# Four products of the first tile without its mask, and a new order of statements and DMAs in a routed feed-forward kernel

## The diff under test

TensorE computes the products of the first tile with experts 0 to 3 in the slot of its router, without asking the bits; where no token chose such an expert, its mask multiplies the product by zero. The low part of x's rows stays on GpSimd, except for the first pair, where VectorE makes it in one instruction. The norms of the router's columns are summed and raised to a power in the first slot, and the first split of a weight moves there too. The order of statements changes on all five queues; the output weights are requested ahead of the next rows of x, x is read again for the sum at the end of a slot, and the store of the router's weights stands between the two stores of the output.

```diff
     SL = SP_ * SW
+    GUESSED = 4
     SA = 256.0
...
 
-            def slot(S_, F, Q, A_, O):
-                ahead = S_.back(-2) if S_ is not None else None
-                if ahead is not None and not (isinstance(ahead.n, int) and ahead.n >= PAIRS):
-                    sp.wait_ge(x_split, S_.done)
+            def load_x(S_, done):
+                ahead = S_.back(-2)
+                if not (isinstance(ahead.n, int) and ahead.n >= PAIRS):
+                    sp.wait_ge(x_split, done)
                     sp.dma_start(x_sb[:, ahead.slot, :, :], rows(x, ahead)).then_inc(x_in[ahead.slot], 16)
+
+            def load_out_weights(Q):
                 if is_first(Q):
...
                         sp.dma_start(wo_raw[:, e, :], wo[e, :, :]).then_inc(wo_in, 16)
+
...
+            def store_out(O, t, done):
+                sp.wait_ge(y_ready[t], done)
+                sp.dma_start(out[bass.ds(O.n * 2 + t, 1), :, :].rearrange("o s c -> (o s) c"),
+                             xo_sb[:, O.slot, t, :]).then_inc(y_stored[O.slot], 16)
+
+            def slot(S_, F, Q, A_, O):
+                def run(step, pair, *more):
+                    if pair is not None:
+                        step(pair, *more)
+
+                s_done, q_done, q_stored, a_before, a_turn, o_done = (
+                    None if p is None else kept(value(p)) for p, value in (
+                        (S_, lambda p: p.done), (Q, lambda p: p.done), (Q, lambda p: 16 * p.done),
+                        (A_, lambda p: p.before), (A_, lambda p: 32 * p.turn), (O, lambda p: p.done)))
+                run(load_out_weights, Q)
+                if S_ is not None:
+                    load_x(S_, s_done)
                 if A_ is not None:
-                    after(sp, y_stored[A_.slot], 32 * A_.turn)
-                    sp.dma_start(xo_sb[:, A_.slot, :, :], rows(x, A_)).then_inc(xo_in[A_.slot], 16)
+                    widen_weights(A_, a_before)
+                if O is not None:
+                    store_out(O, 0, o_done)
+                if Q is not None:
+                    store_weights(Q, q_done, q_stored)
+                if O is not None:
+                    store_out(O, 1, o_done)
                 if A_ is not None:
-                    after(sp, ao_e_ready[1], A_.before)
...
-                if Q is not None:
-                    done, stored = kept(Q.done), kept(16 * Q.done)
-                    sp.wait_ge(weightT_copied, done)
...
-                if O is not None:
-                    for t in range(2):
-                        sp.wait_ge(y_ready[t], O.done)
...
+                    load_x_again(A_, a_turn)
 
...
                                    op=ALU.mult).then_inc(x_was_scaled, 1)
-                pool.wait_ge(x_was_scaled, F.done)
+                pool.wait_ge(x_was_scaled, F.before)
                 pool.tensor_tensor(out=x_lo[:], in0=x_scaled[:], in1=x_hi[:], op=ALU.subtract).then_inc(x_split, 1)
...
             def slot(S_, F, Q, A_, O):
+                if O is not None:
+                    weigh(O, 0)
+                    weigh(O, 1)
                 if S_ is not None:
...
                         first_norms()
-                if O is not None:
-                    weigh(O, 0)
-                    weigh(O, 1)
                 if F is not None:
...
                     size_of_pooled(F)
-                if S_ is not None:
+                if S_ is not None and not is_first(S_):
                     rows_low(S_)
...
             def take_first(Q, t):
+                if is_first(Q) and t == 0:
+                    act.wait_ge(bits_ready, 1)
                 act.wait_ge(expert_ready[t * E], Q.done)
...
 
-                out_weights_high(A_, 0)
                 run(take_first, Q, 0)
...
                     weight_high(1)
+                out_weights_high(A_, 0)
+                run(exp_attention, A_)
                 if is_first(Q):
                     weight_high(4)
-                run(exp_attention, A_)
                 run(pooled_high, F, 0)
...
                 run(weighted_high, O, 1)
+                if is_first(S_):
+                    act.wait_ge(b1_in, 16)
                 if is_first(Q):
                     weight_high(5)
-                if is_first(S_):
-                    act.wait_ge(b1_in, 16)
-                run(copy_p2, A_)
                 if is_first(Q):
                     weight_high(6)
-                run(copy_weights, Q, A_)
                 if is_first(Q):
                     weight_high(7)
+                run(copy_p2, A_)
                 if S_ is not None and not is_first(S_):
                     blocked_positions(S_)
+                if is_first(F):
+                    weight_high(2)
                 run(x_high, S_)
-                if is_first(F):
-                    weight_high(2)
+                run(copy_weights, Q, A_)
                 run(rows_high, S_)
+                run(copy_ao, A_)
+                out_weights_high(A_, 2)
+                run(take_first, Q, 1)
                 if is_first(S_):
...
                     weight_high(0)
-                run(copy_ao, A_)
-                out_weights_high(A_, 2)
-                run(take_first, Q, 1)
                 run(tanh, S_)
+                out_weights_high(A_, 4)
                 run(exp_router, F)
-                out_weights_high(A_, 4)
                 if is_first(S_):
                     blocked_positions(S_)
+                out_weights_high(A_, 6)
                 run(exp_front, S_)
...
                     weight_high(3)
-                out_weights_high(A_, 6)
 
...
                 dve.tensor_tensor(out=sim_sq[:], in0=sim_sb[:], in1=sim_sb[:], op=ALU.mult).then_inc(sim_sq_ready, 1)
+
+            def first_rows_low():
+                dve.wait_ge(x_hi_ready, 1)
+                dve.scalar_tensor_tensor(out=x_lo[:], in0=x_sb[:, 0, :, :], scalar=SX, in1=x_hi[:], op0=ALU.mult,
+                                         op1=ALU.subtract).then_inc(x_split, 1)
 
...
                 run(max_attention, A_)
+                route(Router.inverse_sums)
                 run(take_expert, Q, 0, 1)
-                route(Router.inverse_sums)
-                if is_first(F):
-                    shares_of_all()
-                    sums_of_columns()
-                    weight_low(0)
-                route(Router.shares)
                 if is_first(Q):
                     weight_low(4)
+                run(take_expert, Q, 0, 2)
+                if is_first(F):
+                    shares_of_all()
                 run(pooled_low, F, 0)
-                run(take_expert, Q, 0, 2)
+                route(Router.shares)
                 run(pooled_low, F, 1)
+                out_weights_low(A_, 0)
                 run(take_expert, Q, 0, 3)
-                out_weights_low(A_, 0)
-                if is_first(F):
-                    router_columns()
+                if is_first(F):
                     weight_low(1)
...
                     weight_low(5)
-                run(weighted_low, O, 0)
                 if is_first(Q):
                     weight_low(6)
+                if is_first(F):
+                    router_columns()
+                run(weighted_low, O, 0)
                 run(factors, A_)
...
                 route(Router.norms, Router.guard_norms, Router.inverse_norms)
-                run(take_expert, Q, 0, 6)
                 if is_first(Q):
                     weight_low(7)
+                run(take_expert, Q, 0, 6)
                 route(Router.logit_scales, Router.scale_logits)
                 run(x_low, S_)
-                route(Router.logits)
+                route(Router.logits, Router.differences)
                 if is_first(S_):
...
                 run(take_expert, Q, 0, 7)
-                route(Router.differences, Router.comparisons)
+                if is_first(S_):
+                    first_rows_low()
+                route(Router.comparisons)
                 run(weighted_low, O, 1)
                 run(take_expert, Q, 1, 1)
-                route(Router.gates)
                 out_weights_low(A_, 2)
-                route(Router.two_best)
+                route(Router.gates, Router.two_best)
                 run(add_x, O, 0)
-                route(Router.set_mask, Router.keep_mask, Router.sum_weights)
+                route(Router.set_mask, Router.keep_mask)
                 run(take_expert, Q, 1, 2)
                 run(find_bits, F)
+                route(Router.sum_weights)
+                if is_first(S_):
+                    weight_low(0)
                 run(max_front, S_)
+                run(take_expert, Q, 1, 3)
+                if is_first(S_):
+                    sums_of_columns()
+                out_weights_low(A_, 4)
+                run(take_expert, Q, 1, 4)
+                run(take_expert, Q, 1, 5)
                 if is_first(F):
                     weight_low(2)
-                run(take_expert, Q, 1, 3)
-                run(take_expert, Q, 1, 4)
-                out_weights_low(A_, 4)
```

(123 more changed lines are left out.)

## The computation

```python
attn_in = tanh(einsum('bsd,da->bsa', x, W1) + b1)
scores = einsum('bsa,a->bs', attn_in, v)
p = softmax(where(mask_of_type(itok), scores[:, None, :], -1e30))
h = einsum('bjl,bld->bjd', p, x) / count            # pooled rows
xn, sn = h / norm(h), sim / norm(sim, axis=0)       # column norms of sim
logits = xn @ sn - sigmoid(gates)
mask = relu(logits) > 0                             # or the two best, where none is
w = softmax(where(mask, relu(logits), NEG))
q, k, v = (einsum('tc,ecd,te->td', h, W, mask) for W in (q_proj, k_proj, v_proj))
attn = softmax(causal(q @ k.T / sqrt(128))) @ v
out = x + einsum('td,edc,te->tc', attn, o_proj, mask * w)
```

## Baseline

| what | before |
|---|---|
| median of 3 runs | 1207.18 us (1206.78 to 1208.73) |
| the profiled execution | 1207.36 us, span 1205.5 us |
| TensorE (PE) busy | 1126.9 us, 93% |
| VectorE (DVE) busy | 764.7 us, 63% |
| ScalarE (ACT) busy | 410.5 us, 34% |
| GpSimd (POOL) busy | 391.0 us, 32% |
| mean granted TensorE clock | 0.979 |

### One profiled run, no edit

One profiled execution on the slowest core, in us unless ns is written; L12 is line 12 of the kernel. 1 busy time (PEld: TensorE's weight loads), 2 busy tenths in 40 slices (PEclk: granted clock), 3 DMA queues, 4 the chain that ended last, 5 costly groups with the idle time before them and its releaser, 6 DMA issues.

```text
span 1205.5 us, 23836 instructions
## 1 busy us (share of the span) xinstructions
PE 1126.9 (93%) x8157; PEld 717.0 (59%) x8157; DVE 764.7 (63%) x1807; ACT 410.5 (34%) x975; POOL 391.0 (32%) x356
## 2 busy tenths in 40 slices
PE   3689998999999989899999999999999999989997
PEld 2456665655665656566666666665666666655553
DVE  2867667677556776685775766655654667576542
ACT  3544333343322343343432333322432233332012
POOL 3323332333233323332332333323232323423111
PEclk9799999999999999899999999999999999989998
DMA  6321222112222222022222221122202221211012
GB/s 176 114 89 71 88 80 73 49 67 88 85 87 87 79 79 86 18 93 81 87 87 87 87 79 44 52 87 79 79 17 87 87 73 62 91 70 60 21 71 97
DMA packets 47746, 93.34 MB, mean 77 GB/s; under 512 B 4704, under 2 KB 18016, under 8 KB 43616
## 3 DMA queue, kind: packets, MB, share of 16 engines
q1 hardware_dynamic: 47712, 92.87, 21.9%
HBM read 75.81 MB, written 17.04 MB: 77 GB/s over the span
## 4 chain that ended last, share of the span: by engine, by line
PE 82%; DVE 8%; ACT 3%; issue 3%; POOL 1%; DMA 1%; SPq 1%; DVEq 0%; POOLq 0%
PE ps_out L1169 16%; PE ps_qkv L1109 9%; PE ps_qkv L1110 8%; PE ps_qkv L1111 8%; PE ps_out L1109 6%; PE ps_out L1110 6%; PE ps_out L1111 6%; PE ps_tall L1109 2%; PE ps_tall L1018 2%; PE ps_tall L1110 2%; PE ps_tall L1111 2%; PE ps_front L1028 2%; PE ps_attn L1128 2%; DVE qkv L737 1%; DVE beats L883 1%
## 5 line engine op out<-in xcount | busy, mean ns | idle before, releaser
L438 POOL TENSOR_TENSOR ao_e<-wide_weight,aoT 128x1024 f32<-128x1024 f32 x64 | 151.5, 2386 | 287.0 <-DMA wide_weight<-weight_rows 244.6
L1109 PE MATMUL ps_qkv<-w_hi,pool_hl 128*128 128x384 f16 x676 | 221.6, 328 | 4.6 <-DVE qkv L737 3.7
L1110 PE MATMUL ps_qkv<-w_lo,pool_hl 128*128 128x384 f16 x676 | 221.7, 328 | 0.0
L1111 PE MATMUL ps_qkv<-w_hi,pool_hl 128*128 128x384 f16 x676 | 221.7, 328 | 0.0
L737 DVE SCALAR_TENSOR_TENSOR qkv<-ps_qkv,mask_share,qkv 128x384 f32<-128x384 f32 x224 | 137.2, 612 | 72.0 <-PE ps_qkv L1112 71.7
L737 DVE SCALAR_TENSOR_TENSOR qkv<-ps_out,mask_share,qkv 128x384 f32<-128x384 f32 x160 | 98.2, 614 | 91.6 <-PE ps_out L1112 91.4
L1109 PE MATMUL ps_out<-w_hi,pool_hl 128*128 128x384 f16 x448 | 147.2, 329 | 1.7 <-DVE w_lo L713 1.7
L1111 PE MATMUL ps_out<-w_hi,pool_hl 128*128 128x384 f16 x448 | 147.4, 329 | 0.0
L1110 PE MATMUL ps_out<-w_lo,pool_hl 128*128 128x384 f16 x448 | 147.3, 329 | 0.0
L454 POOL TENSOR_TENSOR sq_half<-pool_sq 128x256 f32<-128x256 f32 x64 | 47.1, 737 | 280.4 <-ACT pool_sq L577 280.4
L526 ACT ACTIVATE qkv<-ps_qkv,mask_share 128x384 f32<-128x384 f32 x64 | 37.2, 581 | 291.3 <-PE ps_qkv L1112 291.2
(11 more groups left out here) (181 smaller groups left out, 2285.5 us busy)
## 6 DMA issues: line engine op xcount, KB each, us to landing
wide_weight<-weight_rows SPq DMA_DIRECT2D x32, 1024.0 KB, 7.3
x_sb<-in_x_dram SPq DMA_DIRECT2D x32, 512.0 KB, 3.4
xo_sb<-in_x_dram SPq DMA_DIRECT2D x32, 512.0 KB, 4.8
out_dram<-xo_sb SPq DMA_DIRECT2D x64, 256.0 KB, 2.0
w_raw<-in_L_ffn_q_proj_dram SPq DMA_DIRECT2D x8, 256.0 KB, 4.2
w_raw<-in_L_ffn_k_proj_dram SPq DMA_DIRECT2D x8, 256.0 KB, 4.7
w_raw<-in_L_ffn_v_proj_dram SPq DMA_DIRECT2D x8, 256.0 KB, 5.2
wo_raw<-in_L_ffn_o_proj_dram SPq DMA_DIRECT2D x8, 256.0 KB, 4.5
```

Source lines behind the costliest of these rows:

```text
L438: pool.tensor_tensor(out=ao_e[:, t, :, :], in0=wide_weight[:, t, :, :], in1=aoT[:, t:t + 1, :].broadcast_to([P, E, S]), op=ALU.mult)\
L1109: pe.matmul(psum, hi[:, c, :], w_hi[:, e, c, :], start=(c == 0), stop=False)
L1110: pe.matmul(psum, hi[:, c, :], w_lo[:, e, c, :], start=False, stop=False)
L1111: pe.matmul(psum, lo[:, c, :], w_hi[:, e, c, :], start=False, stop=(c == NC - 1))
```

## On the chip

The kernel now needs 0.76% less time.

| what | before | after |
|---|---|---|
| median (9 runs each) | 1207.3 us (1203.36 to 1209.95) | 1199.05 us (1193.56 to 1201.76) |
| ratio to before, 95% interval | | 0.9924 (0.9904 to 0.9943) |
| the profiled execution's span | 1205.5 us | 1197.2 us |
| mean granted TensorE clock | 0.979 | 0.987 |

The medians differ by 8.25 us, where 13 us were forecast; the ratio puts the change at 0.76%.

The account below looks back on a forecast made before the run. TensorE was taken to bound the kernel nearly everywhere after the start, so time saved there is kept unless the loop opens waits. The terms, 7.6 - 2 + 3 + 2 + 2.5, gave about 13 us: 1194 us, range 1184 to 1203 us.

Parts of the forecast that it names:

- Pooling starts 9.3 us earlier: At the start: pooling begins just after p1T_lo, 9.3 us earlier; weight split 1 takes back 1.7, leaving about 7.6 us.
- the early power: First slot: the norms' power runs there and VectorE makes x_lo before the first maxima; together pooling starts 9.3 us earlier.
- The first product without its bit: At the start: the unmasked first product stands ahead of the next hidden layer and may cost it 2 us.
- The other three: First tile: the other three unmasked products fill the time TensorE waited for the bits, a gain of about 3 us.
- The output weights, requested earlier: At the start: the output weights are loaded before the wait for x_lo instead of behind it, gaining 2 us.
- The new order nets 2 to 3 us in the loop: Loop: scores and count get a product ahead, p1's transposes lose theirs; net gain 2 to 3 us.
- The rival of the forecast: Each of 32 slots loses 0.6 us more than the start gains, giving about 1215 us; chance of slower 0.08.

## Looking back

### Why the prediction held in direction and overshot in size

The forecast was 1194 us and a gain of about 13 us; the change took 1199.05 us, a gain of 8.25 us, inside the range given. **The main cause of the gain is that the low part of the first pair's rows no longer waits on GpSimd behind the power of the router's column norms.** With that one instruction moved to VectorE, and nothing else changed, the kernel took 1195.29 us against 1207.53 (ratio 0.9907). With everything of the change but the work on the first tile, it took 1206.78 us (ratio 0.9998).

The clock did not make this lead, though the kernel before has a stretch at a granted clock of 0.50 from 35 to 50 us, and the changed one has 1.00 there. The lead stands at the second pair's transposes of x, which began at 35.79 us before and at 28.53 us with the one instruction moved. From there to the third pair's it took 28.6 us with that stretch and 28.5 us without it, and the kernel with the new order alone has 1.00 from 20 to 60 us and no lead.

A lead is how much earlier the same statement starts than in the kernel before. By the forecast's sum it would have been 7.6 us at the second pair's transposes of x, 5.6 behind the first product, 8.6 behind the other three, 10.6 behind the output weights and 13 at the end. Measured were 6.6 us at the second pair's transposes, 6.3 at its scores, 5.8 at the third pair's transposes, 7.5 at the fourth's and 8.3 at the end of the span. The misses have both signs and partly cancel, so that the total lies in the range is partly luck.

The terms of the forecast, one by one:

- *Pooling starts 9.3 us earlier, of which 7.6 us stay behind a weight split that moved ahead of the router's columns.* Right in kind, and 1 us too high: in the changed kernel pooling started at 19.19 instead of 27.61 us, 8.4 us earlier, and 6.6 us were left at the second pair's transposes. The one instruction alone moved pooling to 18.86 us, and those transposes by 7.3 us; the lead then stood at 7.4 us at the sixth pair. What was credited jointly to the early power was not needed: left in its old slot (20.88 to 23.97 us), it delayed nothing that pooling waits for, and the router's columns by 0.27 us. GpSimd had done its work in written order: it stood 9.95 us waiting for the sums of squares while x's high part was ready at 7.83 us, then took 3.10 us for the power, and only then touched x. This agrees with the Trainium skill, PSUM — Partial Sum Buffer, section "Engine vs sequencer instructions", which has the queues of ScalarE, VectorE and GpSimd as strictly first in, first out.
- *The first product without its bit costs 2 us ahead of the next hidden layer.* Too dear by 1.7 us. The lead at the second pair's transposes was 6.60 us and at its scores, behind the hidden layer, still 6.34 us (36.18 against 42.52). The product's twelve matmuls started at 30.93 us at half rate, 0.32 us apart, and the last of them 0.16 us apart; the hidden layer behind them then ran at full rate, 0.27 us a matmul instead of 0.42.
- *The other three fill TensorE's wait for the bits, 3 us.* This step failed. Without all four products the kernel took 1199.16 us against 1199.05 with them. They do fill a wait, but they stand ahead of the transposes of p1 (the pooling weights), for which ScalarE idled 3.76 us, and that engine's next tasks are the copy of p1 and the high part of expert 4's weights (weight 4). TensorE then waited 1.35 us for the split of weight 4 and 1.84 us for that of weight 5. The work was moved ahead of the wait, and the wait moved behind it:

```profile
43.58 0.34 PE L1160 MATMUL ps_out<-w_hi,pool_hl 128*128 128x384 f16 x1 [0.29 <-DVE w_lo L748]
...
46.95 0.22 PE L1090 MATMUL ps_tall<-p1T_hi,x_hi 128*128 128x128 f16 x1 [1.02 <-DVE p1T_lo L795]
...
49.79 0.33 PE L1149 MATMUL ps_qkv<-w_hi,pool_hl 128*128 128x384 f16 x1 [1.35 <-DVE w_lo L748]
```

  These are TensorE's rows of the kernel after: the last of the four products, the pooling of the second pair, and the first product that waits for weight 4.
- *The output weights, requested earlier, bring 2 us.* True where it acts and not at the end. In the changed kernel the lead rose by 1.7 us from the third pair's transposes to the fourth's. Added to the moved low part alone, the earlier request brought the fourth pair's transposes 1.75 us forward; by the eighth pair that was given back in a stretch at a granted clock of 0.66, and the time was 1198.55 us against 1195.29.
- *The new order nets 2 to 3 us in the loop.* This step failed. From the sixth pair's transposes of x to the last's the new order took 4.8 us longer (means of three profiles in either order), 4.2 of them between the thirteenth and the seventeenth pair; behind the last transposes it took 3.7 us less, which the forecast had no term for. The forecast let a lead be lost only to new waits in the loop. Yet TensorE's idle time from the sixth pair to the last is 31.4 us before and 32.0 after, and the lead fell from 7.5 us at the sixth pair to 0.4 at the seventeenth. Of these 7.0 us, 5.1 go with a clock granted lower (time times the missing share: 6.8 us before, 11.9 after) and 1.0 with idle time. What makes the clock fall there stays open.

The rival of the forecast, that the new order would cost more than the start gains, did not come about either: the new order alone took 1206.78 us, what the kernel before takes (ratio 0.9998, 0.9983 to 1.0013).

Whether the moved instruction alone is faster than the whole change is open: 0.9907 (0.9885 to 0.9928) and 0.9924 (0.9904 to 0.9943) overlap. Of the 11.9 us between the profiles of the kernel before and of the one with that instruction moved, 7.4 stand from the second pair on, and the other 4.5 came behind the sixth pair, where the clock fell less often in that execution (10.2 against 17.3 us of time times the missing share). Two other repairs of GpSimd's queue were not tried: to move only the power ahead, and to put it behind x's rows. An estimate for the first: the power ended at 18.4 us in the changed kernel, and x's rows took 4.1 us on GpSimd before, so that pooling would start near 22.5 us instead of 18.86.

### What to carry to other kernels

A wait for an off-path engine is first a question of what stands ahead of the awaited instruction in that engine's queue, and of what that in turn waits for: here a 128x8 operation for a later use held a 128x1024 one, and one instruction on another engine freed it. Work put ahead of a wait gains only if no other engine needs what it pushes back; follow the pushed statement to its consumer. And when a change has one clear repair and a reshuffle, run the repair alone: it had the whole gain here.

### What was not expected of the hardware

- At the start matmuls run at half rate while the granted clock reads 1.00. In the kernel after, 128x384 matmuls started 0.32 us apart from 30.93 us on and 0.16 us apart from about 33.5 us on, the spacings of the two levels (1.2 and 2.4 GHz), and the window from 20 to 40 us shows 1.00. Three microseconds before that TensorE had idled for 6.01 us. The mean clock's difference of 0.979 to 0.987 is for the most part a stretch at 0.50 from about 35 to 50 us, which the profile before has and the profile after has not, and which cost the start next to nothing: from the second pair's transposes of x to the third's, 28.6 us with it and 28.5 us in the kernel with one instruction moved, whose clock is granted at 1.00 there and whose first matmuls there ran at half rate as well.
- The places at which the clock falls in the loop recur from run to run at the same slots: near 490 to 510 us in all six profiles, near 190 to 200 us in the four that request the output weights earlier and in neither of the others.
- A VectorE subtraction of two SBUF tiles that takes 1.22 us took 3.16 us when GpSimd's x_lo was running (median and maximum of ao_lo after; 1.43 us at most before). After, 25 of its 64 executions took over 1.5 us, and each of these began while x_lo ran; before, none of the 64 did. In the kernel after:

```profile
471.10 2.13 POOL L476 TENSOR_TENSOR x_lo<-x_scaled,x_hi 128x1024 f16<-128x1024 f32 x1
471.17 3.16 DVE L832 TENSOR_TENSOR ao_lo<-ao_e,ao_hi 128x1024 f16<-128x1024 f32 x1
```

  GpSimd's instruction began 0.07 us earlier and ended at 473.23, and 1.10 us later VectorE was done: it stood for nearly the whole of it. The Trainium skill, SBUF — State Buffer, section "Who interferes with whom", says that a VectorE instruction with two SBUF inputs contends with a GpSimd one that reads SBUF, and calls the ports that the two share an exclusive lock; the trace agrees. In sum ao_lo took 126.1 us instead of 83.0, and TensorE waited for it once, 2.1 us, before and after alike.
